# First chunk of a selective scan: decays and diagonals placed elsewhere; last chunk written out in an order of its own

## The edit

In the first chunk, ScalarE makes the first eight decays of stream 0 between its copies of the parts of u, VectorE makes all 16 diagonals behind the second half of dt and u, and one load of the second half's u is issued ahead of a load of C. The last chunk leaves the slots: its post work is done for three groups of tiles (tiles 0 and 1, tile 2, tile 3), each with statistics of its own, both norms on VectorE and the linear layer per tile, with a buffer of its own for each group. VectorE scans the second-last unit before it computes the shift of the chunk before, and does the last product with C, which GpSimd did. The stores of the last chunk go out per group.

```diff
--- before.py
+++ after.py
@@ -66,6 +66,7 @@
 STATS = {5: (0, 0), 9: (0, 1), 12: (1, 0), 15: (1, 1)}
 MEAN, SQUARES = slice(1, 6, 3), slice(2, 6, 3)
 LAST_SLOT = [6, 11, 14, UPC + 3]
+END = (slice(0, QT), slice(QT, QT + 1), slice(QT + 1, LT))
 
 
 class Chunk:
@@ -180,6 +181,9 @@
         stats = sb("stats", [P, LT // QT, QT * 3])
         rstd = sb("rstd", [P, LT])
         shift = sb("shift", [P, LT])
+        end_stats = sb("end_stats", [P, 6, 6])
+        end_moments = sb("end_moments", [P, 6, 2])
+        end_rstd = sb("end_rstd", [P, 6, 2])
 
         dbx = [pb(f"dbx{k}", [P, G // GB, GB, LS]) for k in range(2)]
         y = [pb(f"y{h}", [P, LT, P]) for h in range(H)]
@@ -191,7 +195,8 @@
             proj_ok b1_ok b2_ok b3_ok
             abs_z exp_z w_z ln_z rp_ok v_ok dtt_ok ut_ok u1_ok u2_ok u3_ok aarg_ok afirst_ok
             decay_ok decay0_ok scan_ok past_ok first_ok carry_ok dbx_ok prod_ok y_ok y_sum0 y_sum1
-            stats_ok lnv_ok rstd_ok shift_ok xn_ok xnt_ok out_ok""".split()
+            stats_ok lnv_ok rstd_ok shift_ok xn_ok xnt_ok out_ok
+            end_prod end_bn end_st end_ln end_rs end_xn end_tr end_xnt end_ffn end_out""".split()
         S = {n: sem(n) for n in names}
         c_in = [[sem(f"c_in{a}{b}") for b in range(NLS)] for a in range(NG)]
         xt_in = [sem("xt_in0"), sem("xt_in1")]
@@ -199,6 +204,22 @@
         u_first = [[sem(f"u_first{q}{part}") for part in range(PARTS)] for q in range(2)]
         u_out, u_in = [sem("u_out0"), sem("u_out1")], [sem("u_in0"), sem("u_in1")]
     
+        end, tail = Chunk(NCH), Chunk(NCH - 1)
+        spare = dbx[ring(end, 1, 2)][:, 0].rearrange("p g l -> p (g l)")
+        end_bank = [misc[0], misc[1], spare]
+        end_xnt_buf = [e_t[:, :, :].rearrange("p t d -> p (t d)").rearrange("p (h l) -> p h l", h=H),
+                       w_t[:, 0, :].rearrange("p (h l) -> p h l", h=H), w_t[:, 1, :].rearrange("p (h l) -> p h l", h=H)]
+
+        def end_tiles(g):
+
+            return range(END[g].start, END[g].stop)
+
+        def end_scalars(k, g, t):
+
+            m = 3 * k + g
+            mean = end_stats[:, m, 1 + 3 * t:2 + 3 * t] if g == 0 else end_moments[:, m, 0:1]
+            return mean, end_rstd[:, m, t:t + 1]
+
         block = ctx.enter_context(nc.Block())
 
 
@@ -344,16 +365,22 @@
             first_u_load(0, 2)
             first_u_save(1, 1)
             first_u_save(1, 2)
+            first_u_load(1, 0)
             c_load(first, 0, 1, None)
-            for part in range(PARTS):
-                first_u_load(1, part)
+            first_u_load(1, 1)
+            first_u_load(1, 2)
             for ng, ls in ((0, 2), (0, 3), (1, 0)):
                 c_load(first, ng, ls, None)
             sp.wait_ge(S["zero1_ok"], 1)
-            for i in range(NCH + 2):
+            for i in range(NCH):
                 for s in range(UPC):
                     slot(Chunk(i), s)
-            sp.wait_ge(S["stored"], 16 * 2 * NCH)
+            store(tail + -1, 1)
+            for g, done in ((0, 2), (1, 3), (2, 4)):
+                sp.wait_ge(S["end_out"], done)
+                sp.dma_start(out[rows(tail, len(end_tiles(g)) * P, END[g].start * P), :].rearrange("(t p) d -> p t d", p=P),
+                             xs[tail.par][:, END[g], :]).then_inc(S["stored"], 16)
+            sp.wait_ge(S["stored"], 16 * (2 * NCH + 1))
             sp.wait_ge(S["c_out"], 16 * NCH)
             sp.wait_ge(S["b_out"], 16 * NCH)
             for q in range(2):
@@ -429,16 +456,17 @@
             pool.wait_ge(S["aneg_ok"], 1)
             for s in range(UPC):
                 prep(first, s)
-            for i in range(NCH + 1):
-                for s in range(UPC if i < NCH else 4):
+            for i in range(NCH):
+                for s in range(UPC):
                     slot(Chunk(i), s)
+            slot(end, 1)
 
 
         @block.scalar
         def _(act):
-            def first_decays(steps):
-
-                for n in range(G):
+            def first_decays(steps, channels):
+
+                for n in channels:
                     nc.scalar.activation(decay[0][:, steps, n, 1:LS],
                                          dtt[0][:, 0, :].rearrange("p (s l) -> p s l", l=LS)[:, steps, 1:LS],
                                          ACT.Exp, scale=a_neg[:, 0, n:n + 1]).then_inc(S["decay0_ok"], 1)
@@ -674,17 +702,53 @@
                 act.wait_ge(S["proj_ps"], q + 1)
                 nc.scalar.activation(proj[:, q * QL:(q + 1) * QL], misc[q][0:PROJ, 0:QL], ACT.Identity,
                                      bias=proj_bias[:]).then_inc(S["proj_ok"], 1)
+            between = {7: range(0, 2), 9: range(2, 5), 10: range(5, G)}
             for s in range(1, UPC):
                 for place in range(2):
                     prep(first, s, place)
-            act.wait_ge(S["aneg_ok"], 1)
-            act.wait_ge(S["zero_ok"], 2)
+                if s == 7:
+                    act.wait_ge(S["aneg_ok"], 1)
+                    act.wait_ge(S["zero_ok"], 2)
+                if s in between:
+                    first_decays(slice(0, NLS // 2), between[s])
             act.wait_ge(S["dtt_ok"], 2)
-            for q in range(2):
-                first_decays(slice(q * NLS // 2, (q + 1) * NLS // 2))
-            for i in range(NCH + 2):
+            first_decays(slice(NLS // 2, NLS), range(G))
+            for i in range(NCH):
                 for s in range(UPC):
                     slot(Chunk(i), s)
+
+            def end_root(k, g):
+
+                m = 3 * k + g
+                act.wait_ge(S["end_st"], m + 1)
+                n = 2 if g == 0 else 1
+                var, scale = (end_stats[:, m, SQUARES], 1.0 / D) if g == 0 else (end_moments[:, m, 1:2], 1.0)
+                root = end_rstd[:, m, 0:n]
+                nc.scalar.activation(root, var, ACT.Ln, bias=eps_col[:], scale=scale).then_inc(S["end_ln"], 1)
+                act.wait_ge(S["end_ln"], m + 1)
+                nc.scalar.activation(root, root, ACT.Exp, scale=-0.5).then_inc(S["end_rs"], 1)
+
+            def end_xnt(g):
+
+                act.wait_ge(S["end_tr"], g + 1)
+                act.wait_ge(S["ffn_ps"], tail.times(LT))
+                n = P * len(end_tiles(g))
+                nc.scalar.activation(end_xnt_buf[g], end_bank[g][:, 0:H * n].rearrange("p (h l) -> p h l", h=H),
+                                     ACT.Copy).then_inc(S["end_xnt"], 1)
+
+            copy_y(tail, 0, slice(0, LT), LAST_SLOT[2])
+            copy_y(tail, 1, END[0], UPC - 1)
+            normalise_out(tail + -1, 1)
+            copy_y(tail, 1, END[1], UPC + 1)
+            end_root(0, 0)
+            copy_y(tail, 1, END[2], LAST_SLOT[3])
+            end_root(0, 1)
+            end_xnt(0)
+            end_root(0, 2)
+            end_xnt(1)
+            end_xnt(2)
+            for g in range(3):
+                end_root(1, g)
 
 
         @block.vector
@@ -862,24 +926,71 @@
                 last = nc.vector.tensor_tensor(own, own, ident[:], ALU.add)
             last.then_inc(S["tern_ok"], 1)
 
-            def first_diagonal(steps):
+            def first_diagonal():
 
                 dve.wait_ge(S["b0_in"], 16)
                 dve.wait_ge(S["mask_ok"], 3)
-                for l in steps:
+                for l in range(BL):
                     nc.vector.tensor_scalar(b_diag[0][:, :, l, :], b_rows_first[:], own_step[:, l:l + 1], None,
                                             ALU.mult).then_inc(S["b_first"], 1)
 
             for s in range(UPC):
                 for place in range(2):
                     prep(first, s, place)
-                if s == 5:
-                    first_diagonal(range(0, BL // 2))
-            first_diagonal(range(BL // 2, BL))
+            first_diagonal()
             add_past(first, 0)
-            for i in range(NCH + 2):
+            for i in range(NCH):
                 for s in range(UPC):
                     slot(Chunk(i), s)
+
+            def end_stats_of(k, g):
+
+                m = 3 * k + g
+                if k == 0:
+                    dve.wait_ge(y_sum[0], tail.times(1, 1))
+                    dve.wait_ge(y_sum[1], tail.times(2, 1 + g))
+                    rows = xs[tail.par][:, END[g], :]
+                else:
+                    dve.wait_ge(S["end_ffn"], g + 2)
+                    n = len(end_tiles(g))
+                    rows = end_bank[g][:, 0:n * D].rearrange("p (t d) -> p t d", t=n)
+                if g == 0:
+                    nc.vector.bn_stats(end_stats[:, m, :], rows.rearrange("p t d -> p d t")).then_inc(S["end_st"], 1)
+                else:
+                    nc.vector.bn_stats(end_stats[:, m, :], rows[:, 0, :]).then_inc(S["end_bn"], 1)
+                    dve.wait_ge(S["end_bn"], 2 * k + g)
+                    nc.vector.bn_aggr(end_moments[:, m, :], end_stats[:, m, :]).then_inc(S["end_st"], 1)
+
+            def end_norm(k, g):
+
+                dve.wait_ge(S["end_rs"], 3 * k + g + 1)
+                for t, tt in enumerate(end_tiles(g)):
```

(71 more changed lines are left out.)

## The computation

```python
proj = x @ x_proj_w.T + x_proj_b
dt_r, Bm, C = jnp.split(proj, [64, 80], axis=-1)
dt = softplus(dt_r @ dt_proj_w.T + dt_proj_b)
dA = exp(dt * A)                     # A = -exp(A_log), per channel and state
dBX = (dt * x)[..., None] * Bm[:, :, None, :]
# scan along the rows: state = dA * state + dBX
y = einsum('bldn,bln->bld', states, C)
x = layernorm(x + y)
x = layernorm(x + x @ w_ternary.T * alpha + bias)
```

## Baseline

| what | before |
|---|---|
| time, median of 3 runs (lowest to highest) | 809.34 us (808.71 to 809.92) |
| the profiled execution's own time | 807.23 us |
| its span in the profile | 805.4 us |
| VectorE busy | 734.7 us (91%) |
| GpSimd busy | 683.7 us (85%) |
| TensorE busy | 694.2 us (86%) |
| ScalarE busy | 595.4 us (74%) |
| granted TensorE clock, mean | 0.982 |
| TensorE clock in the stretch from 780 to 806 us | 0.70 |
| first scan (L724) begins, last scan ends | 34.84 us, 783.57 us |

### Profiler output for the unedited kernel

The page is one execution under the profiler, slowest core; times in us unless marked ns, Lnnn a source line. Parts: engine busy times, 40 slices in busy tenths (PEclk is TensorE's granted clock), DMA queues, the critical chain, the costliest instruction groups (busy, mean ns, idle before and its releaser), DMA issues.

```text
span 805.4 us, 19510 instructions
## 1 busy us (share of the span) xinstructions
PE 694.2 (86%) x7206; PEld 609.3 (76%) x7206; DVE 734.7 (91%) x790; ACT 595.4 (74%) x1181; POOL 683.7 (85%) x574
## 2 busy tenths in 40 slices
PE   5488889798998979798897979899897989989885
PEld 3277788687887868787787868788786887878773
DVE  5569999999999999999999999999999999999981
ACT  4676688778788777878887777877877787787523
POOL 2159999898989989898989989899998999999980
PEclk9979999999999999999999999999999999999996
DMA  4868586684958667494956758596674858666100
GB/s 109 175 199 213 153 186 201 156 233 99 233 160 211 181 164 223 117 244 126 220 176 153 219 134 216 156 218 188 158 217 126 210 164 207 189 157 198 32 27 27
DMA packets 190019, 136.47 MB, mean 169 GB/s; under 512 B 84898, under 2 KB 169700, under 8 KB 189924
## 3 DMA queue, kind: packets, MB, share of 16 engines
q1 hardware_dynamic: 188962, 134.42, 62.8%
q10 hardware_dynamic: 962, 0.80, 0.3%
HBM read 111.59 MB, written 23.59 MB: 168 GB/s over the span
## 4 chain that ended last, share of the span: by engine, by line
POOL 74%; issue 21%; PE 2%; POOLq 1%; ACT 1%; DMA 1%; DVE 0%; SPq 0%; ACTq 0%; DVEq 0%
POOL states L423 65%; POOL past L391 7%; POOL a_first L406 2%; POOL carry L396 1%; PE misc L1044 1%; DMA w_proj<-in_xproj_t 1%; PE misc L1086 0%; POOLq L390 0%; POOLq L134 0%; PE misc L1030 0%; PE y L932 0%; PE misc L970 0%; POOLq L422 0%; ACT e_t L607 0%; PE misc L1042 0%
## 5 line engine op out<-in xcount | busy, mean ns | idle before, releaser
L423 POOL TENSOR_TENSOR states<-states,c_all 128x1024 f32<-128x1024 f32 x256 | 605.5, 2367 | 20.9 <-DVE states L724 2.1
L724 DVE TENSOR_TENSOR_SCAN states<-decay,dbx 128x1024 f32<-128x1024 f32 x256 | 583.4, 2280 | 21.3 <-ACT decay L455 8.9
L455 ACT ACTIVATE decay<-dtt,a_neg 128x508 f32<-128x508 f32 x504 | 327.4, 711 | 0.0
L904 PE MATMUL dbx<-b_diag,u_stack 128*128 128x64 bf16 x4096 | 273.5, 246 | 18.4 <-DVE states L724 15.4
L932 PE MATMUL y<-ident,states 128*128 128x128 f32 x2048 | 271.7, 276 | 9.5 <-POOL states L423 5.9
L904 PEld LDWEIGHTS dbx<-b_diag,u_stack 128*128 128x128 bf16 x4096 | 247.9, 122 | 36.9 <-DVE states L724 22.2
L932 PEld LDWEIGHTS y<-ident,states 128*128 128x128 f32 x2048 | 236.2, 143 | 37.1 <-POOL states L423 14.3
L391 POOL TENSOR_TENSOR past<-a_first,states 128x8 f32<-128x8 f32 x192 | 53.7, 279 | 55.6 <-DVE states L724 54.5
L1044 PE MATMUL misc<-w_ffn,e_t 128*128 128x256 f32 x256 | 74.3, 413 | 0.0
L496 ACT ACTIVATE u_parts<-misc 128x512 bf16<-128x512 f32 x32 | 19.1, 596 | 55.8 <-PE misc L979 55.8
L585 ACT ACTIVATE rstd<-stats,eps_col 128x2 f32<-128x2 f32 x64 | 18.7, 292 | 56.3 <-DVE stats L788 56.3
(11 more groups left out here) (75 smaller groups left out, 546.2 us busy)
## 6 DMA issues: line engine op xcount, KB each, us to landing
c_all<-c_scr SPq DMA_DIRECT2D x128, 512.0 KB, 4.9
u_stack<-u_scr SPq DMA_DIRECT2D x256, 128.0 KB, 3.7
u_scr<-u_parts SPq DMA_DIRECT2D x30, 384.0 KB, 4.4
out_y<-xs SPq DMA_DIRECT2D x32, 256.0 KB, 3.3
xt<-in_x_t SPq DMA_DIRECT2D x14, 512.0 KB, 5.1
b_diag<-b_scr SPq DMA_DIRECT2D x240, 8.0 KB
b_scr<-b_parts SPq DMA_DIRECT2D x16, 128.0 KB, 2.0
u_scr<-u_parts SPq DMA_DIRECT2D x6, 128.0 KB, 1.9
```

Of the source, the lines that this page charges most:

```text
L423: nc.gpsimd.tensor_tensor(h[:], h[:], c_all[:, g // H, ls], ALU.mult).then_inc(S["prod_ok"], 1)
L455: nc.scalar.activation(decay[g][:, :, j, 1:LS], dtt[c.par][:, h, :].rearrange("p (s l) -> p s l", l=LS)[:, :, 1:LS], ACT.Exp, scale=a_neg[ ...
L724: nc.vector.tensor_tensor_scan(out=states[r][:].rearrange("p g l -> p (g l)"), data0=decay[g][:, ls].rearrange("p g l -> p (g l)"), data1= ...
L904: last = nc.tensor.matmul(dbx[r][:, b, :, k * BL:(k + 1) * BL].rearrange("p g l -> p l g"), u_stack[c.par][:, blk, h * P:(h + 1) * P], b_d ...
```

## Timing with the edit

New time over old: 0.9861, so faster.

The changed kernel takes 798.65 us (797.21 to 798.95, 4 runs) where the kernel before took 809.63 us beside it (808.71 to 810.48, 4 runs): a ratio of 0.9861, 95% interval 0.9844 to 0.9878, about 11 us. The profiled execution after took 797.21 us, with a span of 795.5 us. So the two traces account for 9.9 us (805.4 to 795.5); the profiled execution after was the shortest of its four.

What follows compares the result with a forecast made beforehand. The prediction took VectorE and GpSimd to bound the kernel between its ends, which the change leaves alone. Start (2.0 us) and end (3.3 us) summed to 5.3 us, giving 804.0 us, range 800.5 to 807.0.

Steps and rivals of the forecast that it cites:

- the end: From the second-last scan on: scan not waiting, faster last product and finer groups, less an earlier copy; 3.3 us saved.
- TensorE's clock: Last four linear-layer tiles: 2.07 us each at the lower clock, 1.13 at the higher; no gain from it summed.
- a norm that stood behind a copy: Last chunk's first-half norm in ScalarE's queue; the prediction named no such wait and gave it no time.
- a side remark: Linear layer at the end: shorter idle time might keep TensorE at the higher clock, up to 4 us more gain.
- the likeliest case: Whole kernel: start and end together save 5.3 us, giving 804.0 us; faster by over 0.2% at 0.90.
- The finer groups themselves: Last chunk: finer groups hide the second transposes and shorten the last statistics and store; 1.2 us saved.
- The scan that no longer waits for the shift: Second-last scan: no longer waits for the shift, 0.60 us idle and 1.02 us long; 1.5 us saved.
- The last product on VectorE: Last product with C: 2.35 us on GpSimd becomes about 1.3 us on VectorE; 1.1 us saved.
- The copy of tile 2 ahead of the last sum: Last chunk: copying tile 2 before the last sum gives back 0.5 us.
- The start: First chunk: earlier second half of dt and earlier loads bring first fill and scan 1.8 us forward; 2.0 us counted.

Runs made afterwards that it cites:

- two instructions of the kernel before moved: Kernel before, with the second-last scan ahead of the shift and the last chunk's first-half norm ahead of the last copy out of y: 802.42 us, ratio 0.9942.

## Looking back

### Why the prediction was wrong

The prediction was 804.0 us, 5.3 us off the kernel before, with a range down to 800.5; the measured time was 798.65 us, 11 us off. The direction was right; the end was sized at 3.3 us and was worth 8.7 us in the traces (the last scan 1.62 us earlier by its order, and 7.07 us behind it). The 5.4 us between them are mostly two terms that the sum put at nothing: TensorE's clock with 3.2 us, and a norm that stood behind a copy with 1.5 us.

**The main cause.** The gain is the end of the kernel. From the end of the last scan to the end of the span the kernel before needed 21.85 us and the changed one 14.78 us. With the start of the change alone the ratio was 0.9991 (0.9969 to 1.0014), which can't be told from no change. With TensorE kept busy by matmuls that nobody reads, so that its clock stayed at 1.00 (2.4 GHz; 0.50 is 1.2 GHz), the kernel before took 18.02 us there and the changed kernel 14.13 us: 3.83 us and 0.65 us less than each without them. So of the 7.07 us, 3.9 us are order, product and groups (the norm ahead of the copy 1.5 us, the product 1.2 us, the groups 1.2 us), and 3.2 us are TensorE's clock, which was back before the linear layer in the changed kernel and only after half of it in the kernel before. These are single traces. The timed runs agree in size: filling the kernel before gave 0.9944, some 4.5 us, and from there to the filled changed kernel (0.9878) it is another 5.3 us (estimates from the ratios, on two chips). Filling the changed kernel gave nothing that can be measured (0.9878 against 0.9861, their intervals overlap).

**The clock, left out of the sum: the step that failed first.** The prediction kept two tiles of the linear layer at 2.07 us and two at 1.13 us, and named up to 4 us more, if the clock stayed high, as a side remark. The changed kernel ran all four at 1.13 us. The trace of the kernel before showed what was at stake: the granted clock fell after TensorE had sat idle for 3.84 us and stayed low for 13.6 us, and the change shortens just that idle time, to 2.21 us. The shorter idle time did not keep the clock high; it fell all the same and came back after 3.4 us. A cost that depends on what the change moves belongs in the likeliest case.

What brings the clock back early stays open. With the last product put back on GpSimd alone, 1.16 us later, it was low for 13.6 us, the part behind the last scan grew by 5.14 us in the trace, and the time was 801.12 us. But with two instructions of the kernel before moved, the same idle times ahead of the last two sums (2.2 and 1.5 us) were followed by only 3.4 us of low clock. And with the start of the change alone, and so the end of the kernel before, the clock was low through all four tiles and the part behind the last scan took 23.73 us in place of 21.85. So a part of what a single trace says of the clock is how that execution happened to fall.

**The norm behind the copy, put at nothing: the second step that failed.** The prediction saw grouping and not the queue. In the kernel before, the norm of the first half stood behind the last copy out of y in ScalarE's in-order queue and began at 788.40 us, though its shift was there at 786.01 us. With that norm moved ahead of the copy, and TensorE filled in both kernels, the part behind the last scan goes from 18.02 to 16.54 us: 1.48 us. The finer groups themselves were sized at 1.2 us and gave about that: 1.1 us behind the last tile, where the last group is shorter, and 0.15 us in between.

**The scan that no longer waits for the shift: 1.5 us, measured 1.62 us.** Right, but the 1.02 us of the shift is not its work: 256 elements take 0.13 us after. Before, it started at 777.48 us, while GpSimd's product ran from 776.12 to 778.47 us, and it ended just behind it; the next shift (784.77 us, 1.24 us long) ended with the product at 786.01 us in the same way. Both shift operands lie in SBUF. That is what the Trainium skill, "SBUF — State Buffer", section "Who interferes with whom", states: a VectorE instruction with two SBUF inputs and a GpSimd instruction that reads SBUF contend for a shared port, and the later one waits until the other has ended. The traces agree, with 1.02 and 1.24 us against 0.13 us.

**The last product on VectorE: 1.1 us, measured 1.17 us** (from the last scan's end to the product's end 2.43 us before, 1.26 us after). The product ran behind GpSimd's own last one (780.74 us, that one ended at 780.54 us), so the two did not meet.

**The copy of tile 2 ahead of the last sum: 0.5 us given back, measured 0.2 us** (product's end to the start of the sum 0.23 us after, 0.05 us before). The sum that the copy waits for ran at the higher clock, in 1.09 us where it took 1.97 us before.

**The start: 2.0 us, measured 1.24 us in the profiled run and nothing that can be measured by itself.** The steps up to the first fill were right in kind: VectorE's step came 4.6 us earlier, the late loads were issued 1.7 us earlier, the fill started 1.4 us earlier (forecast 1.8). The second half's u came about 1.0 us earlier (fill at 42.02 before, 41.00 after) where 2.3 us were forecast. Then the lead met the clock: with the start alone the fifth scan began at 55.07 us, against 55.03 before, since TensorE was still at 0.50 and the fill took 1.82 us in place of 1.06. Over the eight traces the fifth scan began at 55.03, 55.46, 55.32 and 56.00 us with the old start, and at 55.07, 54.00, 53.76 and 56.72 us with the new one: means of 55.5 and 54.9 us, and a spread larger than the difference. How much the start gives on average stays open.

### What to carry to other kernels

At the end of a kernel, list for each in-order queue what stands ahead of the instruction that the chain needs next; an early-ready norm behind a late copy cost 1.5 us, and a small shift ahead of a long scan 1.6 us. Where TensorE falls idle just before its last work, price that work at both clocks: here that was 3.8 us of a 22 us tail, and it was had back with matmuls that nobody reads. With the idle time shortened it came back by itself in two of three traces, so a single trace doesn't settle what the clock costs. A lead of 1 to 2 us gained early in a kernel has to be followed past the next clock change and the next load before it is counted.

### What the runs showed of the hardware that was not expected

- Adding 36 matmuls to TensorE's idle time, with nothing else moved, made the kernel before faster: 0.9944 (0.9926 to 0.9962), with the granted clock at 1.00 through the linear layer in place of 0.50 over half of it.
- 1.16 us of delay became 5.14 us in the trace of one execution, because the clock stayed at 0.50 from about 782.6 to about 796.2 us in place of coming back at 785.7 us. Two kernels with the same idle times of TensorE ahead of their last two sums (2.2 and 1.5 us) had the clock low for 13.6 and for 3.4 us.
- The end of the kernel before took 21.85 us in one trace and 23.73 us in another, where the clock stayed at 0.50 through all four tiles.
- A VectorE instruction of 256 elements took 1.02 and 1.24 us beside a GpSimd product and 0.13 us without one.
- Runs of the kernel before on one chip spread from 805.67 to 811.65 us. The clock's stretches fall differently in the traces, at the start (TensorE back at 1.00 between 51.8 and 55.8 us) and at the end; that these make all of the spread is not shown.
